# Self-attention and output projection of a Perceiver layer as one program per engine

### What does this kernel compute?

```python
def _L0_attn_ref(query, key, value, Wqkv, Wproj, bproj):
    x = jnp.transpose(query, (1, 0, 2)).reshape(sq * b, h)
    mixed = x @ Wqkv.T                       # 2048 rows x 1536; 16 heads of 32
    ...
    attn = jax.nn.softmax(jnp.einsum('gqd,gkd->gqk', q, k) * norm, axis=-1)
    ctx = jnp.einsum('gqk,gkd->gqd', attn, v)
    ctx = ctx.reshape(nh, b, sq, hn)
    ctx = jnp.transpose(ctx, (2, 1, 0, 3)).reshape(sq * b, h)
    out = ctx @ Wproj.T + bproj              # 512 x 512
...
x = x + _L0_attn_ref(_layernorm(x), key, value, Wqkv, Wproj, bproj)
x = x + _L0_ffn_ref(_layernorm(x), ...)      # its first step: scores = xf @ gate_w.T + gate_b + bias, 8 experts
```

### What does the change do?

The two functions become `self_attend_and_project`, with one program per engine and no border between them. The projection weight (`wp`) and the gate rows are loaded during self-attention; the weight's parts take the place of the q and k weights, which are done by then. The last block leaves the loop: around its two softmaxes the weight and the first three chunks of tiles 0 to 3 are split, and TensorE multiplies those chunks (`EARLY`); the fourth chunk (`LATE`) follows after the last weighted sums. Projected tiles have four PSUM banks and four pairs of split buffers instead of two. VectorE's order per tile becomes add of tile n, norm of tile n-1, split of tile n+4, gate scores of tile n-2. Two experts are loaded ahead of the first tile and one per tile after it, each issued behind that tile's stores. The rolled loop over the middle tiles is written out.

```diff
-def self_attend(nc, wqkv_t, x_res, mixed, ident, minus_half, eps):
+def self_attend_and_project(nc, wqkv_t, wproj_t, bproj, gate_t, gate_b, bias, expert_rows, outer, x_res, mixed, logits,
+                            x_rows, out, ident, minus_half, eps):
...
+        ps_y = [bank[:, :] for bank in ps_m] + [ps_s[:, i, :] for i in range(2)]
+        ps_yt = [ps_s[:, 2 + i, :] for i in range(2)]
+        ps_r = [bank[:, 0:E] for bank in ps_o]
...
+        EARLY, LATE = list(range(MC - 1)), [MC - 1]
...
+                for c in range(MC):
+                    if c == MC - 1:
+                        sp.wait_ge(xt_ready, TILES)
+                    sp.dma_start(wp_raw[c], wproj_t[c * P:(c + 1) * P, :]).then_inc(wp_in[c], 16)
+                sp.wait_ge(qkv_ready, UNITS * BLOCKS)
+                sp.dma_start(b_in[:, :], bproj.rearrange("(a m) -> a m", a=1).to_broadcast([P, M])).then_inc(b_loaded, 16)
+                sp.wait_ge(out_ready, QUARTERS * GROUPS)
+                sp.wait_ge(wp_lo, MC)
...
+                load_expert(0)
+                load_expert(1)
+                for n in range(TILES):
+                    sp.wait_ge(b_added, n + 1)
+                    sp.dma_start(out[n * P:(n + 1) * P, :], x_res[:, n, :]).then_inc(out_stored, 16)
+                    sp.wait_ge(y_normed, n + 1)
+                    sp.dma_start(x_rows[n * P:(n + 1) * P, :], y_norm[n % 2][:, :]).then_inc(norm_stored[n % 2], 16)
+                    load_expert(n + 2)
...
+                score(LAST, 0)
+                project(0, EARLY)
+                score(LAST, 1)
+                for n in range(1, RING):
+                    project(n, EARLY)
+                weigh(GROUPS - 1, 0)
+                weigh(GROUPS - 1, 1)
+                weigh(GROUPS - 1, 2)
+                project(0, LATE)
+                weigh(GROUPS - 1, 3)
+                for n in range(1, RING):
+                    project(n, LATE)
+                pe.wait_ge(rows_in, 48)
+                pe.wait_ge(out_copied, QUARTERS * GROUPS)
+                for n in range(RING, TILES):
+                    project(n, EARLY + LATE)
+                    turn(n - RING)
+                    if n > RING:
+                        route(n - RING - 1)
+                for n in range(TILES - RING, TILES):
+                    turn(n)
+                    route(n - 1)
+                route(TILES - 1)
...
+                wp_high(0)
+                c_high(0, EARLY)
+                for c in range(1, MC):
+                    wp_high(c)
+                c_high(1, EARLY)
+                collect(LAST, 0)
+                c_high(2, EARLY)
+                exp(LAST, 0)
+                collect(LAST, 1)
+                c_high(3, EARLY)
+                place(LAST, 0)
+                exp(LAST, 1)
+                place(LAST, 1)
+                for n in range(QUARTERS):
+                    regroup(GROUPS - 1, n)
+                    c_high(n, LATE)
+                for n in range(TILES):
+                    if n + RING < TILES:
+                        c_high(n + RING, EARLY + LATE)
+                    yt_copy(n)
...
+                def norm(n):
+                    dve.wait_ge(y_root, n + 1)
+                    if n >= 2:
+                        dve.wait_ge(yt_ready, n - 1)
+                        dve.wait_ge(norm_stored[n % 2], 16 * (n // 2))
+                    dve.tensor_scalar(y_norm[n % 2][:, :], x_res[:, n, :],
+                                      y_moments[:, n % 2, 0:1], y_var[:, n % 2, 1:2],
+                                      ALU.subtract, ALU.mult).then_inc(y_normed, 1)
...
+                wp_low(0)
+                c_low(0, EARLY)
+                for c in range(1, MC):
+                    wp_low(c)
+                c_low(1, EARLY)
+                shift(LAST, 0)
+                c_low(2, EARLY)
+                normalise(LAST, 0)
+                shift(LAST, 1)
+                c_low(3, EARLY)
+                normalise(LAST, 1)
+                for n in range(RING):
+                    c_low(n, LATE)
+                add(0)
+                c_low(RING, EARLY + LATE)
+                for n in range(1, TILES):
+                    add(n)
+                    norm(n - 1)
+                    if n + RING < TILES:
+                        c_low(n + RING, EARLY + LATE)
+                    if n >= 2:
+                        add_bias(n - 2)
+                norm(TILES - 1)
+                add_bias(TILES - 2)
+                add_bias(TILES - 1)
```

More of the change, by code:

```diff
@@ L1336, in self_attend @@
     RING = 4
+    E = gate_t.shape[1]
+    EXPERTS, _, RAW = expert_rows.shape
+    TILES = BLOCKS * T
+    J = P // mixed.shape[3]
+    LAST = BLOCKS - 1
     with ExitStack() as stack:
         mem = Memory(nc, stack, "s")
-        w_hl = mem.pair("w", [P, MC, 3 * M])
+        gate_sb = mem.sbuf("gate_sb", [P, MC, E])
+        gate_bias = mem.sbuf("gate_bias", [P, 2, E])
         stats = mem.sbuf("stats", [P, T, 6])
@@ L1343, in self_attend, with right @@
         x_var = mem.sbuf("x_var", [P, T, 2])
[L1344 to L1348, removed]
+        y_stats = mem.sbuf("y_stats", [P, 2, 6])
+        y_moments = mem.sbuf("y_moments", [P, 2, 2])
+        y_var = mem.sbuf("y_var", [P, 2, 2])
+        spare = mem.sbuf("spare", [P, 5])
         top = mem.sbuf("top", [P, H])
-        shifted = mem.sbuf("shifted", [P, H, Q])
-        exps = mem.sbuf("exps", [P, H, Q])
         total = mem.sbuf("total", [P, H])
         share = mem.sbuf("share", [P, H])
[L1354 to L1357, removed]
+        with ExitStack() as attention:
+            own_mem = Memory(nc, attention, "s")
+            def right(name, shape, dtype=F32):
+                return own_mem.sbuf(name, shape, dtype, side="right")
+            wqk_hl = own_mem.pair("wqk", [P, MC, 2 * M])
+            wv_hl = own_mem.pair("wv", [P, MC, M])
+            x_hl = [right(f"x_{part}", [P, MC, W], F32R) for part in ("hi", "lo")]
+            x_norm = right("x_norm", [P, T, M])
+            qk_t = [right(f"qk_t{i}", [P, 2 * HG, W]) for i in range(2)]
+            v_sb = [right(f"v_sb{i}", [P, T, M]) for i in range(4)]
+            scores, shifted, exps, probs, probs_t = [
+                right(name, [P, H, Q]) for name in ("scores", "shifted", "exps", "probs", "probs_t")]
+            own = [right(f"own{i}", [P, H, P]) for i in range(TOGETHER)]
+            wp_raw = [right(f"wp_raw{c}", [P, M])[:, :] for c in range(MC - 1)] + [x_norm[:, 0, :]]
+        wp_hl = mem.pair("wp", [P, MC, M])
+        c_hl = [mem.pair(f"c{i}", [P, MC, P]) for i in range(RING)]
+        y_norm = [mem.sbuf(f"y_norm{i}", [P, M]) for i in range(2)]
+        yt_sb = [mem.sbuf(f"yt_sb{i}", [P, MC, P]) for i in range(2)]
+        b_in = mem.sbuf("b_in", [P, M])
+        raw = outer.sbuf("raw", [P, EXPERTS, RAW], side="right")
         piece = [own[2 + j // 2][:, j % 2 * H // 2:(j % 2 + 1) * H // 2, :].rearrange("p h w -> p (h w)")
@@ L1393, in self_attend, with splits_upto, half_of_piece @@
         out_copied = mem.sem("out_copied")
+        rows_in = mem.sem("rows_in")
+        b_loaded = mem.sem("b_loaded")
+        wp_in = [mem.sem(f"wp_in{c}") for c in range(MC)]
+        wp_hi = mem.sem("wp_hi")
+        wp_lo = mem.sem("wp_lo")
+        c_hi = mem.sem("c_hi")
+        c_lo = mem.sem("c_lo")
+        y_ready = mem.sem("y_ready")
+        y_added = mem.sem("y_added")
+        b_added = mem.sem("b_added")
+        y_summed = mem.sem("y_summed")
+        y_averaged = mem.sem("y_averaged")
+        y_eps = mem.sem("y_eps")
+        y_root = mem.sem("y_root")
+        y_normed = mem.sem("y_normed")
+        yt_ready = mem.sem("yt_ready")
+        yt_copied = mem.sem("yt_copied")
+        norm_stored = [mem.sem(f"norm_stored{i}") for i in range(2)]
+        out_stored = mem.sem("out_stored")
+        r_ready = mem.sem("r_ready")
+        r_added = mem.sem("r_added")
+        r_done = mem.sem("r_done")
+        expert_in = mem.sem("expert_in")
+        EARLY, LATE = list(range(MC - 1)), [MC - 1]
+        def splits_upto(n, chunks):
+            if n >= RING:
+                return RING + n + 1
+            return n + 1 if 0 in chunks else RING + n + 1
+        def half_of_piece(j, which):
+            if j < PV:
+                return wqk_hl[which][:, :, j * PW:(j + 1) * PW]
+            return wv_hl[which][:, :, (j - PV) * PW:(j - PV + 1) * PW]
         def quadrant(b):
@@ L1422, in _, with load_expert @@
                                  ).then_inc(piece_in[j % RING], 16)
+                sp.dma_start(gate_sb[:, :, :], gate_t.rearrange("(c p) e -> p c e", p=P)).then_inc(rows_in, 16)
+                for j, row in enumerate((gate_b, bias)):
+                    sp.dma_start(gate_bias[:, j, :], row.rearrange("(a e) -> a e", a=1).to_broadcast([P, E])
+                                 ).then_inc(rows_in, 16)
+                for c in range(MC):
[6 more added lines that the diff above has]
+                sp.wait_ge(wp_lo, MC)
+                def load_expert(e):
```

(153 more changed lines are left out.)

223 lines of the change are left out of this document (removed).

### What does the profiler show before the change?

One profiled execution on the slowest core, in us unless ns is written; L12 is line 12 of the kernel. 1 busy time (PEld: TensorE's weight loads), 2 busy tenths in 40 slices (PEclk: granted clock), 3 DMA queues, 4 the chain that ended last, 5 costly groups with the idle time before them and its releaser, 6 DMA issues. The chain is left out here.

```text
span 2482.3 us, 43627 instructions
## 1 busy us (share of the span) xinstructions
PE 2322.3 (94%) x13811; PEld 1999.6 (81%) x13811; DVE 1548.3 (62%) x3993; ACT 1156.6 (47%) x2266; POOL 1110.5 (45%) x961
## 2 busy tenths in 40 slices
PE   7999969999999999999999999799998997758997
PEld 5888858888888888888888888688887886657996
DVE  6555545666666666666666666664444665666764
ACT  4333324555555555555555555543332444214664
POOL 3444435665666566656665666300001111124775
PEclk9999989999999999999999999899998998868998
DMA  4334341222222222222222222475541000643665
GB/s 151 120 118 126 111 154 61 90 77 77 92 87 77 77 96 83 77 82 97 77 77 86 93 77 77 134 206 147 138 129 60 2 1 1 224 137 80 113 115 84
DMA packets 212744, 242.67 MB, mean 98 GB/s; under 512 B 11200, under 2 KB 162752, under 8 KB 211392
## 3 DMA queue, kind: packets, MB, share of 16 engines
q1 hardware_dynamic: 202368, 217.59, 27.8%
q0 software_dynamic: 10304, 24.12, 5.5%
HBM read 153.39 MB, written 88.28 MB: 97 GB/s over the span
## 5 line engine op out<-in xcount | busy, mean ns | idle before, releaser
L907 DVE TENSOR_REDUCE a_k_ms<-a_k_sq 128x4 f32<-128x512 f32 x512 | 344.3, 683 | 137.3 <-ACT a_k_sq L837 135.6
L837 ACT ACTIVATE a_k_sq<-a_ps_keys 128x512 f32<-128x512 f32 x516 | 307.6, 596 | 255.3 <-PE a_ps_keys L23 200.8
L21 PE MATMUL a_ps_keys<-a_wk_hi,a_ctx_t_hi 128*128 128x512 f32 x1024 | 411.6, 402 | 4.6 <-ACT a_k_sq L837 4.6
L23 PE MATMUL a_ps_keys<-a_wk_hi,a_ctx_t_lo 128*128 128x512 f32 x1024 | 406.0, 396 | 0.0
L22 PE MATMUL a_ps_keys<-a_wk_lo,a_ctx_t_hi 128*128 128x512 f32 x1024 | 404.3, 395 | 0.0
L1064 POOL TENSOR_TENSOR a_k_rstd<-a_k_var,all_minus_half 128x16 f32<-128x16 f32 x128 | 372.0, 2906 | 10.4
L1043 POOL TENSOR_TENSOR a_q_lo<-a_q_in,a_q_hi 128x1024 fp32r<-128x1024 f32 x64 | 161.3, 2520 | 260.3 <-DVE a_q_hi L951 260.3
L23 PEld LDWEIGHTS a_ps_keys<-a_wk_hi,a_ctx_t_lo 128*128 128x128 f32 x1024 | 192.9, 188 | 46.0
L21 PEld LDWEIGHTS a_ps_keys<-a_wk_hi,a_ctx_t_hi 128*128 128x128 f32 x1024 | 193.0, 189 | 45.8 <-issue 5.0
L22 PEld LDWEIGHTS a_ps_keys<-a_wk_lo,a_ctx_t_hi 128*128 128x128 f32 x1024 | 194.1, 190 | 40.1
L849 ACT ACTIVATE kept_x_res<-a_ps_turn 128x512 f32<-128x512 f32 x128 | 74.9, 585 | 237.3 <-PE a_ps_turn L810 237.3
(11 more groups left out here) (308 smaller groups left out, 6589.2 us busy)
## 6 DMA issues: line engine op xcount, KB each, us to landing
scores_scratch<-q_staged SPq DMA_DIRECT2D x64, 512.0 KB, 4.1
a_q_in<-scores_scratch SPq DMA_DIRECT2D x64, 512.0 KB, 3.4
values_scratch<-kept_x_res SPq DMA_DIRECT2D x64, 512.0 KB, 2.9
ahead_u_in<-values_scratch SPq DMA_DIRECT2D x64, 512.0 KB, 5.2
a_ctx_t_in<-in_ctx_t SPq DMA_DIRECT2D x64, 258.0 KB, 3.5
a_rows_in<-in_ctx_rows SPq DMA_DIRECT2D x64, 256.0 KB, 3.2
all_raw<-in_experts SPq DMA_DIRECT2D x8, 1473.5 KB
q_x_in<-in_x SPq DMA_DIRECT2D x8, 512.0 KB, 5.5
```

The costliest lines, as they stand in the source:

```text
L21: pe.matmul(out, left_hi, right_hi, start=first, stop=False)
L23: return pe.matmul(out, left_lo, right_hi, start=False, stop=last)
L837: act.activation(k_sq[place][:, :], ps_keys[place][:, :], ACT.Square, scale=float(P) ** -0.5).then_inc(keys_squared, 1)
L907: dve.tensor_reduce(out, k_sq[place][:, :].rearrange("p (h d) -> p h d", h=4), AX_X, ALU.add).then_inc(keys_summed, 1)
```

### How fast was the old version?

| | |
|---|---|
| median of 3 runs | 2479.71 us |
| profiled execution | 2483.98 us, span 2482.3 us |
| granted TensorE clock, mean of the span | 0.966 |
| busy share of the span | PE 94%, PEld 81%, DVE 62%, ACT 47%, POOL 45% |
| last score copy to last probability transpose of self-attention | 2088 to 2102 us of the span |
| projection and routing | 2110 to 2202 us of the span |
| one load of an expert's weights | 1473.5 KB, 8 in all |
| one store of a tile (there are two per tile) | 128 x 512 float32 |

### What happened to the run time?

The edit cost 0.76% of the run time.

The kernel became slower: 2499.70 us median (2498.38 to 2500.57) against 2480.09 us, ratio 1.0076 with a 95% interval of 1.0064 to 1.0087. (Ratios are estimated over all executions and can differ from the quotient of two medians in the third or fourth decimal.) The forecast was 2466 us, 2452 to 2475. The profiled execution after took 2498.38 us, its span 2496.7 us, granted clock 0.963.

The account below looks back on a forecast made before the run. VectorE's pace of 3.65 us a tile, held up by stores queued behind expert loads, was to bound the projection: 12 us less, plus a little from the tail, so 2479.7 - 13.5 = 2466 us, range 2452 to 2475.

Parts of the forecast that it names:

- The head of the stage: Last softmax to first projected add: load and programs' border removed, first add near 2112 us, 15 us earlier.
- The weight and context splits: Ahead of the last two softmaxes: about 4 us on VectorE, partly filling waits; softmax's end at 2103.5 us instead of 2101.68.
- VectorE sets the pace, 3.65 us a tile: Projection behind the first add: 9.03 us per two tiles, VectorE busy 81%; alone, 16 tiles take 57 us, saving 27.
- The norm behind the next add: Projected tiles: normalising a tile after the next one's add hides GpSimd's root, 0.95 us.
- the tail: End of the projection: a little more gain, beyond 12 us, from a tail with fewer splits.
- Stores behind expert loads: Projection: eight expert loads and seven tiles' stores, 15.7 MB, take 45 us, delaying the ninth normalisation; 2452 us without this queueing.
- 13 us at the ninth norm: Ninth normalisation, waiting for the seventh store, starts near 2159 us instead of 2146 if transfers finish in order.
- my 353: Full DMA rate in GB/s, estimated from 293 GB/s at a share of 0.83.
- The strongest way to miss a gain: Projection: loads and stores together get at most 240 GB/s; ninth tile waits until 2178 us, last until 2203, time 2486.
- my 0.04 for slower: Whole kernel: chance given to a slower result, beside 0.88 for faster and 0.08 for within 0.2%.

### Why was the prediction wrong?

The main cause: in the merged program ScalarE makes a tile's high part, the first half of its split, only behind the copy of the transposes of a tile five places earlier, and TensorE makes those transposes only behind the products of the tile just split. So split, products, transposes and copy follow one another: 7.06 us a tile in nine of eleven turns, where the kernel before took 4.5. With the split moved one tile ahead in ScalarE's order, and nothing else changed, the kernel took 2473.01 us instead of 2499.70, which turns a loss of 19.6 us into a gain (ratio 0.9966 to the kernel before).

- **The head of the stage: right.** I put the first added tile at 2112 us instead of 2127.51; it came at 2108.50. Some 1.9 us of that was there already ahead of the first added split (VectorE's last copy of v started at 2084.41 instead of 2086.26). The weight and context splits set in front of the last two softmaxes mostly filled waits: from that copy to the end of the last softmax VectorE took 16.45 us instead of 15.42, so they cost 1.0 us where I had put 1.8. From there to the first norm the stage went from 29.14 to 12.78 us.

- **"VectorE sets the pace, 3.65 us a tile": the step that failed.** VectorE's work was 3.56 us a tile, close to what I counted, but the norms of tiles 0 to 11 came every 6.86 us, with VectorE waiting for ScalarE's high part in each. I took the engine's busy share for a bound on the new order, without following what each engine's program waits for in turn. The kernel before had the same pieces in another order: ScalarE split tile k+1 ahead of copying tile k-2's transposes. The copy that stood ahead of the split was then that of tile k-3, which waits for the products of tile k-1 and not for those of tile k, so one turn of the circle covered two tiles. Four buffers and four banks instead of two didn't help, since the split was issued only when the copy had been made. (Sixteen tiles at 3.65 us are 58.4 us, where I wrote 57; that is no part of the miss.) In the rows of the kernel before, the high part is made right behind a copy, and VectorE's low part, 2.8 us later, has no wait for it:

```profile
2150.39 0.60 ACT L1873 ACTIVATE p_xt_sb<-p_ps_xt 128x512 f32<-128x512 f32 x1 [3.54 <-PE p_ps_xt L1830]
2150.98 0.62 ACT L1865 ACTIVATE p_c_hi<-kept_mixed 128x512 fp32r x1
...
2153.77 0.69 DVE L1894 TENSOR_TENSOR p_c_lo<-kept_mixed,p_c_hi 128x512 fp32r<-128x512 f32 x1
```

- **The norm behind the next add: half right.** It hides GpSimd's root, as I said. It also takes away the add that had covered transposes and gate scores: before, the add of a tile stood between a norm and the gate bias; after, the bias follows the norm, and VectorE waits 2.71 us for the gate scores in the last tiles. With the bias added one tile later the last four intervals took 10.35 us instead of 21.25 and the kernel 2487.32 us. I had expected the tail to shrink a little; it grew by 5.0 us.

- **Stores behind expert loads: the wrong worry for this kernel, and real behind it.** In the kernel after no norm waits for a store, and a turn takes 7.06 us with DMA at a share of 0.71 and at 0.21 alike. With both orders mended, the norms do wait for stores, 5.8 us in five waits, where I had put 13 us at the ninth norm; DMA then moved 415 to 424 GB/s, more than my 353. Tiles 9 to 11, which no store held up, came every 3.63 us there, so VectorE's pace was sized right for a program without the two circles. That kernel took 2459.21 us, ratio 0.9916 (0.9899 to 0.9932): a gain of the size that I forecast was there, behind two orders of instructions.

- **The strongest way to miss a gain** that I named, loads and stores at no more than 240 GB/s, wasn't the one that came. No circle of waits stood among my cases, and my 0.04 for slower was far too low.

- **The clock: a follower.** In nine of eleven turns TensorE's granted clock was 0.76, which makes 1.35 of the 7.06 us, and TensorE's pauses had a part in it: with useless products in the pause the clock was 1.00, the turn 5.71 us and the kernel 2484.25 us, still slower than before, and with the split ahead the clock was 1.00 in all but the first tiles without any filling.

The two changes of order more than account for the loss of 19.6 us: alone they gave 26.7 and 12.4 us, together 40.5. The stretches of the account come from single executions: they add up to 15 us, and the remaining 5 us to the difference of the medians is how far the two profiled executions lie from their medians; where in the program these arose is open.

### What carries over to other kernels?

When programs per engine are merged or reordered, draw the circle for one tile: for each instruction, what stands ahead of it on its own engine, and what that waits for. If the circle comes back to the same instruction of the next tile, its whole length is the pace at best, as the 7.06 us were here, with VectorE busy for 3.56 of them and buffers free; if it comes back two tiles on, as by the order of the kernel before, each tile bears half of it. So issue ahead of a wait whatever doesn't need it. A wait that names an engine which is mostly idle itself (here ScalarE, 1.21 us busy in 7.06) is the sign to look for.

### What did the runs show of the hardware that was not expected?

Loads and stores together moved 424 GB/s at a DMA share of 1.03; I had put 353 from a stretch at 0.83. The Trainium skill, "DMA: Bandwidth & Descriptors", section "Specifications", gives 435 GB/s as the fabric's ceiling and about 358 GB/s as HBM's limit per core; this stretch comes near the first and passes the second. The share alone didn't give the rate: at 0.98 the kernel with TensorE's pause filled moved 341 and 371 GB/s.

TensorE's granted clock was 0.76 in turns of 7.06 us with a pause of 1.23 us in each. Two turns of 5.71 us had the same pause and a clock of 1.00, so the pause alone doesn't decide it; with the pause filled the clock was 1.00 in every turn that had the filling. In the rows of the slow part of a turn a 512-column product took 0.63 us and 0.39 in the fast one, with starts 0.42 to 0.43 and 0.23 us apart; these are the two levels, 1.2 and 2.4 GHz.
